# Four LayerNorm applications per batch computed by ScalarE instead of VectorE, in a fused attention and mixture-of-experts kernel

## The chip, the cores and the metric

The kernel runs on one core of a Trainium2 chip. The metric is the device time of one execution in microseconds (us). A core has TensorE (matrix products and transposes, results in PSUM), VectorE, ScalarE, GpSimd (engines for elementwise work; the profile calls them DVE, ACT and POOL) and SyncE, which here issues the DMAs. Each engine runs its own instructions in order; between engines the program orders the work with semaphores, so an engine that waits holds up everything behind it in its own queue.

## What is computed

The input x has 8 batches of 512 tokens of 128 features, all float32. With LN(x) = (x - mean) / sqrt(var + 1e-5) over the features of a token:

```python
x = x + LN(attn(LN(x)))
x = x + LN(moe(LN(x)))

def attn(x):                       # 16 heads of 8
    xn = rms_norm(x, ln1_w)
    q, k, v = xn @ Wq, xn @ Wk, xn @ Wv
    q, k = normalize(q), normalize(k)          # per head
    a = softmax(where(causal, (q @ k.T + bias) * scale, -1e6))
    y = (a @ v) @ Wo + x
    return relu(rms_norm(y, ln2_w) @ W1) @ W2 + y

def moe(x):                        # 8 experts, the best two per token
    p = softmax(x @ router.T)
    return sum over the top 2: p * (silu(x @ gate.T) * (x @ up.T)) @ down.T
```

The LayerNorms are applied with statistics per token. A token is a partition, so mean and reciprocal root are scalars per partition, and one application to a batch is four instructions, one for each 128 tokens (T = 4).

## The kernel before

A batch is a unit of work (NB = 8). The main loop has NB + 2 = 10 bodies; a body has NU = 20 slots, counted n = 0 to 19. In body b the attention of batch b runs: each slot computes a unit of scores on TensorE (`scores`, L558 to L568), takes their exponential on ScalarE (`exp_unit`, L801), multiplies them by a table of exponentiated biases on VectorE (slots 0, 2, 4 of each five, L357 to L365 and L1089) or GpSimd (slots 1 and 3), and sums the values on TensorE (`pv`, L576). Beside it, in the same body, runs the work behind the attention of batch b - 1 (out projection, second norm, hidden layer, LayerNorm and addition), the routing of batch b - 2, and the work ahead of the attention of batch b + 1 or b + 2.

The order of each engine's queue is written by hand in four tables, `PE_AT`, `ACT_AT`, `DVE_AT` and `POOL_AT`: each names a piece of work and the slot in which the engine takes it up. A negative number means a slot of an earlier body (-10 is slot 10 two bodies ahead of the batch's own). Within a slot the order is that of the code.

The pieces that the change concerns, for batch c:

- `statistics` (L990 to L1007) on VectorE: mean, variance and two reciprocal roots of the input x, for two batches at a time, in slot 10 of bodies 0, 2 and 4. A chain of some 45 small instructions.
- `xar` (L1015): XAR = (x - mean) * root, for the q, k, v products. VectorE, slot 10, two bodies ahead; TensorE transposes XAR in slot 15, ScalarE copies it to XART.
- `xa` (L1024): XA = (x - mean) * root of the plain LayerNorm, which is added to the out projection (L1111, Y). VectorE, slot 6 of body c + 1.
- `ln` (L1298): A = (A - mean) * root, A being what the attention block returns (L1117). VectorE, slot 16. Ahead of it VectorE takes A's statistics (`stats`, L1124 and L1127) and GpSimd the root (`inv_root`, L1397 and L1398, a power on four columns). Behind it, in the same slot, stand the addition to x (L1302) and the statistics of the sum, and in slot 13 of GpSimd's queue that sum's root.
- `xb` (L1309): XB = (x - mean) * root, the routed tokens' rows. VectorE, slot 18. TensorE transposes XB for the router (L651), GpSimd scatters the rows to DRAM.

What stands around them on ScalarE: the squares of Y (`ysq`, L928, slot 13 of a body), whose sums give the root of the second norm (`yroot`, GpSimd slot 12), which A (L1117) needs; the evacuation of the transposed out-projection input (YT, slot 6) and of the hidden layer (slots 9 to 12, L859); the copies of OS bank 0 (slot 15, L852) and of q and k with their squares (slots 16 and 17, L813 and L814).

In bodies 8 and 9 there are no more scores. Body 8 also turns the expert weights round (L673, L676, L348), and from its slot 15 on the first 16 of 72 expert tiles are worked off, one a slot (`step`); in body 8 `ln` stands in slot 18 and `xb` in slot 19 of VectorE's queue. Then comes a loop over the other 56 tiles, and a last stage that adds the two experts' rows, applies the last LayerNorm (Identity on ScalarE with a bias and a scale per token, L964, its bias and scale made on GpSimd, L1469 to L1472) and stores.

Of the kernel before, what the change touches and what calls it, by code (L numbers as in the profile page):

```python
# [18 lines left out]
ALU = mybir.AluOpType  # L19
# [6 lines left out]
P = 128  # L26
# [19 lines left out]
ACT_AT = (dict(val=3, seed=0, xt=-5, qk0=-4, qk1=-3, out0=15, out1=2, rx=1, rexp=16, yt=6, ysq=13, zt=8, h0=9, h1=10, h2=11, h3=12, xb2=5, part0=6, half0=8, last0=9, part1=10, half1=11, last1=12),  # L46
    dict(out1=3, rx=0, xb2=1, rexp=3, yt=6, zt=8, ysq=10, h0=9, h1=10, h2=11, h3=12))
DVE_AT = (dict(norm0=-2, norm1=0, norm2=1, xa=6, xar=-10, lg=1, top2=8, vsum=0, o0=2, o1=4, wo=6, ffn=12, ln=16, place=17, xb=18),
    dict(lg=2, top2=2, vsum=2, place=3, tab0=11, tab1=11, o0=4, o1=5, xa=6, wo=7, ffn=16, ln=18, xb=19))
# [20 lines left out]
def block_kernel(nc, x_d, ln1_d, wq_d, wk_d, wv_d, rel_d, scale_d, wo_d, ln2_d, w1_d, w2_d,  # L70
# [26 lines left out]
    with ExitStack() as ctx:  # L97
# [38 lines left out]
        RR0 = sb("RR0", [P, NT])  # L136
        NWA = sb("NWA", [P, P])
# [25 lines left out]
        NM = sb("NM", [P, 2, T])  # L163
        MH = sb("MH", [P, T])
# [64 lines left out]
        v2_const = sem("v2_const")  # L229
        xa_rdy = sem("xa_rdy")  # L230
# [25 lines left out]
        a_rstd = sem("a_rstd")  # L256
        x1_stat = sem("x1_stat")
# [535 lines left out]
        def _(act):  # L793
# [92 lines left out]
            act.preload_act_table_set("natural_log_exp_and_others")  # L886
            for k in range(4):
                pre_copy(0, k)
            root_seeds(0)
            for m in range(2):  # L890
                first_part(0, m)
                second_part(0, m)
                third_part(0, m)
            for k in range(3):
# [5 lines left out]
            for b in range(NB + 2):  # L900
                at = ACT_AT[b >= NB]
                for n in range(NU):
# [6 lines left out]
                    for m in range(2):  # L909
# [59 lines left out]
        def _(dve):  # L969
# [20 lines left out]
            def statistics(i0, n):  # L990
# [18 lines left out]
            def xar(b):  # L1009

                if b > 0:
                    dve.wait_ge(m0_full, USES0 * (b - 1) + 1)
                for t in range(T):
                    i = T * b + t
# [486 lines left out]
```

## Time and profile before

| | before |
|---|---|
| median of 3 runs | 692.33 us (692.32 to 693.89) |
| the profiled execution | 691.52 us |
| its span in the trace | 689.7 us |
| TensorE busy | 520.0 us, 75% |
| VectorE busy | 476.2 us, 69% |
| ScalarE busy | 373.8 us, 54% |
| GpSimd busy | 339.8 us, 49% |
| stages, from the span's start | preparation to 57, main loop to 516, rest of the expert tiles to 650, last stage to 690 |

The span is the time between the first and the last instruction in the trace. Busy shares are means over stages that are bound by different things. What bounds a stretch is read from the chain of waits: from the last instruction back to what released it, and so on. Start times are microseconds from the span's start; a duration of "x4" is from the first one's start to the last one's end. VectorE and ScalarE instructions overlap a little with their successors. PE is TensorE's matrix products, PEld its weight loads.

### The profile page before, as it was taken

To read this page: it belongs to the slowest core of one execution; us is meant where nothing else is said; L and a number is where in the kernel's file an instruction comes from. 1 tells how busy PE (TensorE), PEld (TensorE's weight loads), DVE (VectorE), ACT (ScalarE), POOL (GpSimd) and SP (SyncE) were. 2 spreads that over 40 slices of the span, in tenths; PEclk is the share of its full clock that TensorE was granted. 3 is DMA by queue.
4 is the path that set the end of the run, shared out by engine and by line. 5 is a ranking of instruction groups with operands and counts; after the bars stand their busy time and mean duration, and the time that the engine had idled before them with its cause. 6 is when DMAs were issued, how large, how long until landed. Compare 5 with 4: busy or idle time off the path is not lost.

```text
span 689.7 us, 13901 instructions
## 1 busy us (share of the span) xinstructions
PE 520.0 (75%) x4382; PEld 375.8 (54%) x4397; DVE 476.2 (69%) x1407; ACT 373.8 (54%) x810; POOL 339.8 (49%) x363
## 2 busy tenths in 40 slices
PE   1436597888688889689889688597885999999500
PEld 1213254555355556355546345377784999999500
DVE  6526878589998898996895885676754555555281
ACT  1355676768558557558567467153541555555242
POOL 4012533454575664464665674571473444444374
PEclk9999989999889979869879799679997999999855
DMA  6883230221311411301412400811121222222192
GB/s 169 101 182 111 71 114 24 92 70 48 112 51 54 128 34 68 121 28 55 127 36 72 129 24 4 265 47 39 45 82 51 61 61 66 59 61 61 49 248 76
DMA packets 50936, 56.81 MB, mean 82 GB/s; under 512 B 7580, under 2 KB 44847, under 8 KB 48448
## 3 DMA queue, kind: packets, MB, share of 16 engines
q1 hardware_dynamic: 46528, 47.64, 25.4%
q0 software_dynamic: 4352, 8.47, 3.7%
q8 instruction: 30, 0.49, 0.3%
q14 instruction: 26, 0.21, 0.1%
HBM read 38.24 MB, written 18.37 MB: 82 GB/s over the span
## 4 chain that ended last, share of the span: by engine, by line
PE 47%; DVE 34%; POOL 6%; issue 4%; DMA 4%; ACT 3%; SPq 1%; DVEq 0%; POOLq 0%; ACTq 0%
PE SC L695 13%; PE OA L705 6%; PE OA L576 6%; PE M L610 3%; PE M L645 3%; DVE STP L1124 2%; PE SC L558 2%; DVE arena L1089 2%; DVE QK L1076 2%; DVE arena L364 2%; PE M L624 2%; DVE XA L1024 1%; DVE PSEL L1166 1%; DVE SS L1056 1%; POOL RZ L1398 1%
## 5 line engine op out<-in xcount | busy, mean ns | idle before, releaser
L801 ACT ACTIVATE arena<-SC 128x1024 f32<-128x1024 f32 x160 | 162.8, 1028 | 90.9 <-PE SC L558 60.9
L576 PE MATMUL OA<-arena 128*32 128x256 f32 (+1 forms) x1536 | 103.5, 395 | 33.0 <-issue 30.7
L695 PE MATMUL SC<-XART,arena 128*128 128x128 f32 (+1 forms) x864 | 110.0, 278 | 5.3 <-DVE arena L1221 5.3
L1418 POOL DMA_INDIRECT ytok<-YS,XG x72 | 71.1, 987 | 82.4 <-ACT YS L875 74.8
L695 PEld LDWEIGHTS SC<-XART,arena 128*128 128x128 f32 (+1 forms) x864 | 102.0, 186 | 6.2 <-DVE arena L1221 6.2
L576 PEld LDWEIGHTS OA<-arena 128*32 128x32 f32 x1536 | 43.9, 120 | 80.2 <-issue 60.7
L1215 DVE TENSOR_TENSOR QK<-PF,SC 128x256 f32<-128x256 f32 (+1 forms) x144 | 44.2, 349 | 58.3 <-ACT PF L869 58.3
L357 POOL TENSOR_TENSOR arena<-arena 128x512 f32<-128x512 f32 x32 | 45.5, 1423 | 78.9 <-ACT arena L801 78.8
L1412 POOL DMA_INDIRECT slots<-XB,IDX x64 | 67.8, 1060 | 28.9 <-issue 21.3
L869 ACT ACTIVATE PF<-SC 128x256 f32<-128x256 f32 (+1 forms) x144 | 39.2, 324 | 70.5 <-PE SC L695 70.4
L705 PE MATMUL OA<-arena,QK 128*128 (+1 forms) x432 | 61.4, 279 | 0.8 <-DVE QK L1215 0.7
L558 PE MATMUL SC<-arena 72*128 72x512 bf16 x128 | 46.8, 459 | 13.1 <-DMA arena<-parts 12.4
L705 PEld LDWEIGHTS OA<-arena,QK 128*128 128x128 f32 (+1 forms) x432 | 55.2, 195 | 1.2 <-issue 1.2
L1221 DVE COPY arena<-arena 128x704 f32 x72 | 38.0, 528 | 20.3 <-issue 18.0
L364 POOL TENSOR_TENSOR arena<-arena 128x512 f32<-128x512 f32 x32 | 42.0, 1314 | 16.6 <-ACT arena L801 16.3
L1089 DVE TENSOR_TENSOR arena<-arena 128x1024 f32<-128x1024 f32 x32 | 40.9, 1278 | 1.8 <-ACT arena L801 1.8
L1397 POOL TENSOR_SCALAR RZ<-MVP 128x4 f32<-128x4 f32 x16 | 11.7, 730 | 53.2 <-DVE MVP L1127 53.2
L1391 POOL TENSOR_TENSOR arena<-arena,CF 128x512 f32<-128x512 f32 x16 | 18.4, 1167 | 38.0 <-ACT CF L897 38.0
L562 PE MATMUL SC<-arena 72*128 72x384 bf16 x128 | 36.7, 340 | 0.4 <-ACT arena L801 0.3
L645 PE MATMUL M<-ZT,W 128*128 128x512 f32 x64 | 33.9, 611 | 1.6 <-issue 1.0
L610 PE MATMUL M<-W,H1T 128*128 128x128 f32 x256 | 30.6, 277 | 3.2 <-ACT H1T L859 3.2
L364 DVE TENSOR_TENSOR arena<-arena 128x512 f32<-128x512 f32 x32 | 23.7, 741 | 13.4 <-ACT arena L801 13.3
(204 smaller groups left out, 1047.5 us busy)
## 6 DMA issues: line engine op xcount, KB each, us to landing
arena<-parts SPq DMA_DIRECT2D x96, 192.0 KB
parts<-PP SPq DMA_DIRECT2D x16, 384.0 KB, 2.5
XG<-slots SPq DMA_DIRECT2D x72, 65.0 KB, 1.9
arena<-ytok SPq DMA_DIRECT2D x16, 256.0 KB, 5.3
X<-in_L_attn_x SPq DMA_DIRECT2D x4, 512.0 KB, 4.8
arena<-toe SPq DMA_DIRECT2D x8, 256.0 KB, 10.4
out<-X SPq DMA_DIRECT2D x8, 256.0 KB, 2.3
arena<-in_L_ffn_down_w SPq DMA_DIRECT2D x1, 1408.0 KB, 6.6
```

The source lines that it names most:

```text
L357: return eng.tensor_tensor(v, v, tab, ALU.mult)
L364: return [eng.tensor_tensor(a, a, TAB[:, h0:h0 + 3:2, P:3 * P], ALU.mult), eng.tensor_tensor(z, z, TAB[:, h0:h0 + 3:2, P:2 * P], ALU.mult)]
L558: mm = pe.matmul(s[:, 512 * i:512 * i + 512], KS[0:ROWS, h, 0:P], QS[0:ROWS, h, :], start=True, stop=True)
L576: mm = pe.matmul(OA[32 * j:32 * j + 32, g // 2, q0:q0 + n], vals[:, t, 32 * h:32 * h + 32], probs(j), start=first, stop=last, skip_group_c ...
L610: mm = pe.matmul(M1[:, P * t:P * (t + 1)], H1T[:, c, P * t:P * (t + 1)], W2[:, c, :], start=c == 0, stop=c == HC - 1)
L645: mm = pe.matmul(M1[:, :], W1[:, P * c:P * (c + 1)], ZT[:, :], start=True, stop=True)
L695: mm = pe.matmul(SC[0:n, r % 2, 512 * m + P * c:512 * m + P * (c + 1)], WSEL[r % 2][:, I * m + i0:I * m + i0 + n], XGT[r % 2], start=True, ...
L705: mm = pe.matmul(OA[:, 0, 0:P], HTB[r % 2][0:n, P * c:P * (c + 1)], WALL[0:n, bass.ds(off + 2 * I + P * c, P)], start=c == 0, stop=c == NI ...
L801: act.activation(EB[u], SC[:, n % 2, :], ACT.Exp).then_inc(exp_done, 1)
L1089: dve.tensor_tensor(e, e, TAB[:, heads, P:3 * P], ALU.mult).then_inc(mul_dve, 1)
L1412: pool.indirect_dma_start(out=slots_d.ap(), out_offset=bass.IndirectOffsetOnAxis(ap=IDX[r][:, k, t:t + 1], axis=0), in_=XB[r][:, t, k, :], ...
L1418: pool.indirect_dma_start(out=ytok_d.ap(), out_offset=bass.IndirectOffsetOnAxis(ap=XG[r][:, D + 1:D + 2].bitcast(I32), axis=0), in_=YS[r], ...
```

## The change

The four applications are moved from VectorE to ScalarE, for all 8 batches. ScalarE computes Identity(x * scale + bias) with scale = root and bias = -mean * root, so the bias has to be made: on VectorE in `statistics` (tile NM0, two more small instructions a call), on GpSimd in `inv_root` (tile NMP: the mean times -1, then times the root; the semaphore that announces the root is raised behind them). XAR now stands in slot 13 of ScalarE's queue, XA in slot 5, ln in slot 15 (16 in body 8), xb in slot 18 (19 in body 8). VectorE keeps the addition of A to x and the statistics of the sum, in the slots that ln had, and waits there for the new semaphore `a_ln`.

```diff
-ACT_AT = (dict(... ysq=13, ..., last1=12),
-    dict(...))
-DVE_AT = (dict(..., xa=6, xar=-10, ..., ln=16, place=17, xb=18),
-    dict(..., xa=6, wo=7, ffn=16, ln=18, xb=19))
+ACT_AT = (dict(... ysq=13, ..., last1=12, xar=-7, xa=5, ln=15, xb=18),
+    dict(..., xa=5, ln=16, xb=19))
+DVE_AT = (dict(..., stat=-10, ..., x1=16, place=17),
+    dict(..., wo=7, ffn=16, x1=18))
...
@@ ScalarE
+            def norm(dst, src, nm, rs):
+
+                for t in range(T):
+                    ins = act.activation(dst[:, t, 0:D], src[:, t, :], ACT.Identity, bias=nm[:, t:t + 1], scale=rs[:, t:t + 1])
+                return ins
+
+            def xar(b):
+
+                act.wait_ge(st_rdy, 1 if b == 0 else 2 + b // 2)
+                if b > 0:
+                    act.wait_ge(m0_full, USES0 * (b - 1) + 1)
+                ts = slice(T * b, T * (b + 1))
+                norm(XAR, X[:, ts, :], NM0[:, 1, ts], RR0[:, ts]).then_inc(xar_rdy, 1)
+
+            def xa(b):
+
+                if b > 0:
+                    act.wait_ge(m1_free, drained(b, "wo"))
+                ts = slice(T * b, T * (b + 1))
+                norm(XA, X[:, ts, :], NM0[:, 0, ts], RS0[:, ts]).then_inc(xa_rdy, 1)
...
+                    if 2 <= due(PRE["xar"], b, n) < NB:
+                        xar(due(PRE["xar"], b, n))
                     for k, name in enumerate(("xt", "qk0", "qk1")):
                         if 2 <= due(PRE[name], b, n) < NB:
                             pre_copy(due(PRE[name], b, n), k)
+                    if 1 <= b <= NB:
+                        c = b - 1
+                        x1 = X[:, T * c:T * (c + 1), :]
+                        if n == at["xa"]:
+                            xa(c)
+                        if n == at["ln"]:
+                            act.wait_ge(a_rstd, c + 1)
+                            norm(A, A, NMP[:, 0, :], RZ[:, 1, :]).then_inc(a_ln, 1)
+                        if n == at["xb"]:
+                            act.wait_ge(x1_rstd, c + 1)
+                            if c >= 2:
+                                act.wait_ge(scattered[c % 2], 16 * 2 * T * (c // 2))
+                            norm(XB[c % 2][:, :, 0, :], x1, NMP[:, 1, :], RZ[:, 2, :]).then_inc(xb_rdy, 1)
...
@@ VectorE
+                mean = MV[:, i0:i0 + n, 0]
+                dve.scalar_tensor_tensor(NM0[:, 0, i0:i0 + n], mean, -1.0, rs, ALU.mult, ALU.mult)
                 link(dve.tensor_tensor(RR0[:, i0:i0 + n], w, rs, ALU.mult))
...
+                dve.scalar_tensor_tensor(NM0[:, 1, i0:i0 + n], mean, -1.0, RR0[:, i0:i0 + n], ALU.mult, ALU.mult).then_inc(st_rdy, 1)
...
-                        if n == at["ln"]:
-                            dve.wait_ge(a_rstd, c + 1)
-                            for t in range(T):
-                                last = dve.tensor_scalar(A[:, t, :], A[:, t, :], MVP[:, 0, t, 0:1], RZ[:, 1, t:t + 1],
-                                                         ALU.subtract, ALU.mult)
-                            link(last)
+                        if n == at["x1"]:
+                            dve.wait_ge(a_ln, c + 1)
                             x1 = X[:, T * c:T * (c + 1), :]
                             link(dve.tensor_tensor(x1, x1, A[:, :, :], ALU.add))
                             stats(x1, 1, x1_stat)
...
@@ GpSimd
-            def inv_root(k, src, scale, eps, done):
+            def inv_root(k, src, scale, eps, done, mean=None):
                 link(pool.tensor_scalar(RZ[:, k, :], src, scale, eps, ALU.mult, ALU.add))
-                pool.tensor_tensor(RZ[:, k, :], RZ[:, k, :], MH[:, :], ALU.pow).then_inc(done, 1)
+                ins = pool.tensor_tensor(RZ[:, k, :], RZ[:, k, :], MH[:, :], ALU.pow)
+                if mean is not None:
+                    link(pool.tensor_scalar(NMP[:, k - 1, :], mean, -1.0, None, ALU.mult))
+                    ins = pool.tensor_tensor(NMP[:, k - 1, :], NMP[:, k - 1, :], RZ[:, k, :], ALU.mult)
+                ins.then_inc(done, 1)
```

## Rows read from the trace of the kernel before

**Rows 1.** The page: busy us, share of the span and instructions of each engine.
```profile
PE 520.0 (75%) x4382; PEld 375.8 (54%) x4397; DVE 476.2 (69%) x1407; ACT 373.8 (54%) x810; POOL 339.8 (49%) x363
```

**Rows 2.** The page: the chain that ended last, shares by engine.
```profile
PE 47%; DVE 34%; POOL 6%; issue 4%; DMA 4%; ACT 3%; SPq 1%; DVEq 0%; POOLq 0%; ACTq 0%
```

**Rows 3.** Chain of waits in time, body 4 to 5: start us, us, what.
```profile
283.77 1.12 DVE A L1298 x4
...
299.57 3.76 DVE QK L1076 x4
...
303.48 1.13 PE M L624 x4
...
325.29 3.82 PE M L610 x32
...
329.14 1.14 DVE A L1117 x4
...
331.68 1.08 POOL RZ L1397
...
332.83 1.34 POOL RZ L1398
...
334.20 0.34 DVE A L1298
```

**Rows 4.** VectorE's groups by line and shape: count | busy us, mean ns | idle before.
```profile
L1024 DVE TENSOR_SCALAR XA<-X,MV,RS 128x128 f32<-128x128 f32 x32 | 26.3, 879 | 0.0
...
L1298 DVE TENSOR_SCALAR A<-A,MVP,RZ 128x128 f32<-128x128 f32 x32 | 8.9, 341 | 6.3 <-POOL RZ L1398 6.3
```

**Rows 5.** ScalarE's timeline, last stage: start us, us of the four together.
```profile
660.05 1.65 ACT L964 ACTIVATE arena<-arena,NM,RZ 128x128 f32<-128x128 f32 x4 [11.45 <-POOL NM L1472]
```

**Rows 6.** GpSimd's timeline, last stage: the mean negated, alone and beside VectorE.
```profile
658.20 0.24 POOL L1470 TENSOR_SCALAR NM<-MVP 128x4 f32<-128x4 f32 x1
...
662.57 0.56 POOL L1470 TENSOR_SCALAR NM<-MVP 128x4 f32<-128x4 f32 x1
```

**Rows 7.** ScalarE's timeline, body 5: first square, exp(16), q and k copy.
```profile
325.95 0.31 ACT L928 ACTIVATE YJ<-Y 128x128 f32<-128x128 f32 x1
...
333.08 1.04 ACT L801 ACTIVATE arena<-SC 128x1024 f32<-128x1024 f32 x1
334.05 0.60 ACT L813 ACTIVATE QK<-M 128x512 f32<-128x512 f32 x1
```

**Rows 8.** Chain of waits in time, behind body 1's statistics of the sum.
```profile
138.01 2.20 issue
...
147.93 1.43 DVE QK L1076 x4
```

**Rows 9.** GpSimd's timeline: root behind the squares, body 5; A's root, body 8.
```profile
327.31 0.19 POOL L1397 TENSOR_SCALAR RZ<-SSY 128x4 f32<-128x4 f32 x1 [4.62 <-ACT YJ L928]
327.58 1.04 POOL L1398 TENSOR_TENSOR RZ<-RZ,MH 128x4 f32<-128x4 f32 x1
...
477.55 1.53 POOL L1398 TENSOR_TENSOR RZ<-RZ,MH 128x4 f32<-128x4 f32 x1
```

**Rows 10.** VectorE's timeline, body 2: Y, end of the statistics, A.
```profile
158.62 0.69 DVE L1111 TENSOR_TENSOR Y<-M,XA 128x512 f32<-128x512 f32 x1
...
174.75 0.66 DVE L1007 TENSOR_TENSOR RR<-NWC,RS 128x8 f32<-128x8 f32 x1
...
177.41 1.12 DVE L1117 SCALAR_TENSOR_TENSOR A<-M,RZ,Y 128x128 f32<-128x128 f32 x4
```

**Rows 11.** TensorE's timeline: out projection of body 2, expert tile 2.
```profile
156.37 1.16 PE L636 MATMUL M<-WO,YT 128*128 128x128 f32 x8
...
478.14 1.99 PE L695 MATMUL SC<-XART,arena 128*128 128x128 f32 x12 [2.13 <-DVE arena L1221]
```

**Rows 12.** Stretches: PE, PEld, DVE, ACT, POOL busy (count), granted clock, DMA share, GB/s.
```profile
134.00:182.40 48.40, 40.81 (x384) 25.36 (x385) 43.51 (x130) 34.77 (x58) 21.55 (x20) 0.96 0.22 71
283.70:334.20 50.50, 42.16 (x352) 25.88 (x353) 41.57 (x102) 31.08 (x52) 28.64 (x30) 0.83 0.21 69
```

More of the change, by code:

```diff
@@ L229, in block_kernel @@
         v2_const = sem("v2_const")
+        st_rdy = sem("st_rdy")
         xa_rdy = sem("xa_rdy")
@@ L256, in block_kernel @@
         a_rstd = sem("a_rstd")
+        a_ln = sem("a_ln")
         x1_stat = sem("x1_stat")
@@ L886, in _ @@
             act.preload_act_table_set("natural_log_exp_and_others")
+            xar(0)
             for k in range(4):
@@ L893, in _ @@
                 third_part(0, m)
+            xar(1)
             for k in range(3):
@@ L1006, in statistics @@
                 rsqrt(w, a, u)
+                mean = MV[:, i0:i0 + n, 0]
+                dve.scalar_tensor_tensor(NM0[:, 0, i0:i0 + n], mean, -1.0, rs, ALU.mult, ALU.mult)
                 link(dve.tensor_tensor(RR0[:, i0:i0 + n], w, rs, ALU.mult))
-            def xar(b):
-                if b > 0:
-                    dve.wait_ge(m0_full, USES0 * (b - 1) + 1)
-                for t in range(T):
-                    i = T * b + t
-                    last = dve.tensor_scalar(XAR[:, t, :], X[:, i, :], MV[:, i, 0:1], RR0[:, i:i + 1], ALU.subtract, ALU.mult)
-                last.then_inc(xar_rdy, 1)
-            def xa(b):
-                if b > 0:
-                    dve.wait_ge(m1_free, drained(b, "wo"))
-                for t in range(T):
-                    i = T * b + t
-                    last = dve.tensor_scalar(XA[:, t, :], X[:, i, :], MV[:, i, 0:1], RS0[:, i:i + 1], ALU.subtract, ALU.mult)
-                last.then_inc(xa_rdy, 1)
+                dve.scalar_tensor_tensor(NM0[:, 1, i0:i0 + n], mean, -1.0, RR0[:, i0:i0 + n], ALU.mult, ALU.mult).then_inc(st_rdy, 1)
             dve.wait_ge(x_in[0], 16)
             statistics(0, T)
-            xar(0)
             dve.wait_ge(w_in, 16 * N_W)
@@ L1233, in _ @@
             statistics(T, HX - T)
-            xar(1)
             dve.wait_ge(bias_in, 16 * (P // COPIES + 2))
@@ L1259, in _ @@
                         norm_apply(due(PRE["norm2"], b, n))
-                    c = due(PRE["xar"], b, n)
-                    if 2 <= c < NB:
-                        if c % 2 == 0:
-                            dve.wait_ge(x_in[c // 2], 16)
-                            statistics(T * c, HX)
-                        xar(c)
+                    c = due(PRE["stat"], b, n)
+                    if 2 <= c < NB and c % 2 == 0:
+                        dve.wait_ge(x_in[c // 2], 16)
+                        statistics(T * c, HX)
                     if b >= 2:
@@ L1303, in _ @@
                             stats(x1, 1, x1_stat)
-                        if n == at["xb"]:
-                            dve.wait_ge(x1_rstd, c + 1)
-                            if c >= 2:
-                                dve.wait_ge(scattered[c % 2], 16 * 2 * T * (c // 2))
-                            for t in range(T):
-                                last = dve.tensor_scalar(XB[c % 2][:, t, 0, 0:D], X[:, T * c + t, :], MVP[:, 1, t, 0:1],
-                                                         RZ[:, 2, t:t + 1], ALU.subtract, ALU.mult)
-                            last.then_inc(xb_rdy, 1)
                     for i, lot in lots_at(b, n):
```

17 lines of the change are left out of this document (8 added, 9 removed).

## The prediction

> **What bounds the kernel now.** I read the page's busy shares first, then its chain shares, then the chain of waits in order of time, then each engine's timeline around the rows concerned. VectorE is busy for 476 of 690 us and ScalarE for 374 [rows 1], and the chain that ended last lies 47% on TensorE, 34% on VectorE and 3% on ScalarE [rows 2]. Read alone, that invites moving VectorE work to ScalarE. The chain in time shows what such a shift is worth. From the LayerNorm of A at 283.77 to 303.48 the chain stays on VectorE's queue; there TensorE's transpose of OS takes over, and to 329.14 it runs through TensorE's M1 work (out projection, hidden layer, the down product of 3.82 us), with ScalarE copies between. Then follow VectorE's A (1.14), its statistics, two small GpSimd operations (the power ends at 334.17) and the next LayerNorm of A at 334.20 [rows 3]. So a body of about 50 us has one stretch of some 20 us that VectorE bounds, one of some 26 us that TensorE bounds, and a serial hop from engine to engine of 5 us. The reader should see that an operation removed from VectorE is worth its time in the first stretch alone.
>
> **The four prices.** One set of four tensor_scalar takes VectorE 1.12 us (283.77 [rows 3]). For XA it takes 879 ns each, 3.5 us a set, because of the moment it falls in [rows 4]. ScalarE's same form, four Identities with bias and scale per token, ends 1.65 us after it starts [rows 5]; the next instruction can start some 0.1 us before that, so I count 1.56 us of ScalarE's queue. The two extra GpSimd operations (negate the mean, multiply by the root) do not stand in this loop; the final stage has the same pair, 0.24 us for one alone and 0.56 us where VectorE is busy beside it [rows 6]. With 0.1 us of waits between them I take 0.5 us a pair, near the row alone, since VectorE sits idle at that point; 1.2 us is the upper end. Nothing excludes a little less than 0.5, but not a gain, because both stand behind the power. A hop to ScalarE and back instead of a local order adds some 0.05 us.
>
> **ln(A) and the addition behind it.** Before, the LayerNorm starts 0.03 us after the power. After, it is 0.5 + 1.65 - 1.12 + 0.05 = 1.1 us longer, serial, in bodies 1 to 6: 6.6 us. In body 7 I count nothing: behind it, without another batch's scores, the xb set stands directly ahead of TensorE's router transposes, and its being computed sooner on ScalarE gives about as much back. VectorE has nothing else to do meanwhile.
>
> **What queues behind that wait on ScalarE.** In slot 15 ScalarE waits for the root, with OS bank 0, exp(16), the QK and square copies, and exp(17) behind it. Before, OS, exp(16) (333.08) and QK (334.05) ran beside the root and the LayerNorm [rows 7]. From the start of exp(16) to that of the QK copy is 0.97 us, and as much from there through the square to exp(17). After, OS (half an exp), exp(16), QK with its square, and exp(17) at full length stand behind ln: 0.5 + 0.97 + 0.97 + 1.03 = 3.5 us until exp(17) is done, while VectorE needs 2.1 us for addition and statistics (0.7 for the addition, as for that of Y over the same 512 columns in a later group, and 1.4 for the statistics, the time from A's end at 330.28 to GpSimd's first operation at 331.68 [rows 3]) before it wants exp(17). That is a new wait of about 1.35 us in the VectorE-bound stretch. What the change takes out of this stretch is the xb set, 1.1 us. Net +0.25 us in each of bodies 2 to 5. In bodies 1 and 6 this stretch is not bound by VectorE: the chain has a gap of 2.20 us there and passes over GpSimd's root and multiply to TensorE [rows 8], so they pay the second GpSimd pair instead, +0.5 us each.
>
> **xar in front of the squares.** ScalarE computes XAR in slot 13, in front of the four squares of Y. These squares start at 325.95 [rows 7], their root ends at 328.62 [rows 9] and A starts at 329.14 [rows 3]: 0.5 us of slack against 1.56 us. So A starts 1.05 us later in bodies 1, 3 and 5. In bodies 2 and 4 VectorE computes statistics for two more batches, which end at 175.41, and A starts at 177.41 [rows 10]. ScalarE now waits for them with the squares queued behind: 175.41 + 0.35 for the two new small operations + 1.6 for XAR + 1.25 for the squares + 1.4 for the root = 180.1, so A starts 2.6 us later. Before, the squares did not have to wait for the statistics. In body 0 and at the start XAR is on the chain: 0.35 + 0.52 = 0.85 us each. Where VectorE no longer does XAR, it was idle or ahead anyway.
>
> **xa.** In body 2 Y starts at 158.62 with no idle time ahead of it, straight behind VectorE's set [rows 10], while TensorE's product was ready at 157.53 [rows 11]. Two more bodies, 3 and 7, show the same pattern (1.2 and 0.6 us); in the others Y waits for TensorE and XA was covered. ScalarE now computes XA in slot 5, ahead of exp(6) and the copy of YT, and delays YT by 0.3 to 0.7 us there. Net gain 0.7 + 0.45 + 0.25 = 1.4 us.
>
> **Body 8.** The expert tiles begin in slot 15. ScalarE waits for A's root in slot 16, ahead of the copies and Silu of tile 1, and TensorE's tile 2 waits for one of those copies. The power ends at 479.08 [rows 9]; with the pair and ln ScalarE is free at 481.4. TensorE's tile 2, which started at 478.14 [rows 11], starts at about 481.7. VectorE, without its set, wins back 1.1 us at the addition, and xb in slot 19 blocks the next Silu again for 1.65 us. I take 3.0 us, between 1 and 5. The crowded ScalarE queue ahead adds 0.3.
>
> **The sum.** Start 0.85, body 0 0.85, body 1 1.05 + 1.1 + 0.5 = 2.65, body 2 2.6 + 1.1 + 0.25 - 0.7 = 3.25, body 3 1.05 + 1.1 + 0.25 - 0.45 = 1.95, body 4 3.95, body 5 2.4, body 6 1.6, body 7 -0.25, body 8 3.3. Together 20.6 us. The expert loop and the last stage do not change. The profiled execution took 691.5 us (span 689.7), 0.8 below the median: 691.5 + 20.6 = 712.1, as a median 713.
>
> **A rule weighed.** Beside VectorE's plain set of 1.12 us stand the 3.5 us of XA [rows 3, 4]. The Trainium skill (SBUF — State Buffer, Who interferes with whom) says that a VectorE instruction in a two-port mode and GpSimd exclude each other for a whole instruction, and ScalarE has its own port. By that rule the change also takes collisions away from what stays behind. The trace agrees for XA. It is the first rival.
>
> **Rivals.** (1) Faster, by relief of the VectorE and GpSimd collisions. Place: the QK normalization, 3.76 us for four [rows 3], which took 1.43 us behind body 1, where GpSimd was quiet [rows 8]. If the shift lets it run clear in bodies 2 to 5 (-2.3 each), with xb gone (-1.1 each), XA gaining 1.4 and the waits on ScalarE covered by that relief, then 15.2 us go and ln's 6.6 and the 1.7 of start and body 0 stay: 691.5 - 6.9, about 685. It decides where the relief in a body exceeds the 3.5 us of ln, squares and exp(17). Against it: the collisions come from GpSimd's own multiplies, which stay. The two may also cancel to within 0.3%. (2) The squares' delay is covered because the down product ends later as well: without 3 x 1.05 + 2 x 2.6 = 8.3 us, about 705. (3) TensorE waits longer and is granted less. It had 0.96 of its full clock over body 2 and 0.83 over the stretch of body 5 [rows 12]; the mean of such stretches is 0.89. If all fall to 0.83, some 24 us of TensorE work in each of 7 bodies get 7% longer: +12, about 725.
>
> That ScalarE must load its table for Identity beside Exp is no case of its own: Identity ran behind Silu without a load in front of it in the last stage [rows 5], and no row shows it beside Exp.
>
> **How the numbers follow.** Forecast as summed 62%; (2) 11%; (3) 15%; (1) 8%; cancelling 4%. The range of 700 to 726 leaves out (1) and the cancelling, 12%, and perhaps 5% beyond its upper end; within it lie the upper end of the GpSimd pairs (0.7 more at nine places, +6) and body 8's ends. Faster by over 0.3% (about what a measurement of this kernel can tell from no change): 8%; within: 4%; slower: 88%.
>
> **What would show it.** VectorE waits for ScalarE about 3 us or more at the addition in every body, and again some 1.3 us at the multiply behind the statistics. A (the down product's consumer) waits for GpSimd's root, not for TensorE. ScalarE shows waits for VectorE's statistics of 4 us or more in bodies 2 and 4. VectorE's busy time falls by more than the 35 us of XA and ln (26.3 and 8.9 [rows 4]), and the span grows all the same. I am wrong if the distance between the LayerNorms of A is not longer by 2 to 4 us in bodies 2 to 5, or if ScalarE reaches ln only after the root is ready.

## The result and the profile after

The changed kernel takes 711.6 us (707.0 to 713.8, 10 runs) against 692.9 us (689.8 to 695.6, 10 runs) of the kernel before on the same chip: a ratio of 1.026, 95% interval 1.023 to 1.029, so 18.8 us slower. The forecast was 713, with 700 to 726. The total was right to 1.4 us. Several of its terms were off by 2 to 3 us each, in both directions, and cancelled, so that a part of this closeness is luck.

The page of the changed kernel, profiled in an execution of 711.0 us: busy us, share and instructions of each engine, then the chain's shares, to be read against [rows 1, 2].

```profile
span 709.2 us, 13948 instructions
PE 539.5 (76%) x4382; PEld 385.1 (54%) x4397; DVE 423.5 (60%) x1289; ACT 419.6 (59%) x938; POOL 346.4 (49%) x395
PE 46%; DVE 24%; ACT 11%; POOL 7%; issue 6%; DMA 4%; SPq 1%; POOLq 0%; DVEq 0%; ACTq 0%
```

VectorE is busy for 52.7 us less, the two engines are now level at 60 and 59%, and the span is 19.5 us longer. In the chain VectorE fell from 34 to 24% and ScalarE rose from 3 to 11%: what left one engine's queue entered another's, at a higher price.

The moved sets as groups of ScalarE, then their neighbours on VectorE (count | busy us, mean ns | idle just before, and what ended most of it). The fourth set, XB, has 13.2 us as well:

```profile
L841 ACT ACTIVATE A<-A,NMP,RZ 128x128 f32<-128x128 f32 x32 | 13.2, 482 | 29.1 <-POOL NMP L1410 29.1
L841 ACT ACTIVATE XAR<-X,NM,RR 128x128 f32<-128x128 f32 x32 | 13.2, 485 | 24.2 <-DVE NM L1052 24.2
L841 ACT ACTIVATE XA<-X,NM,RS 128x128 f32<-128x128 f32 x32 | 13.1, 486 | 0.0
L1143 DVE SCALAR_TENSOR_TENSOR A<-M,RZ,Y 128x128 f32<-128x128 f32 x32 | 9.0, 344 | 31.2 <-POOL RZ L1407 22.9 <-PE M L614 8.3
L1319 DVE TENSOR_TENSOR X<-X,A 128x512 f32<-128x512 f32 x8 | 5.5, 690 | 21.5 <-ACT A L841 21.5
```

Four sets are 52.7 us of ScalarE, and ScalarE stands still for 29.1 us ahead of ln, with its own exponentials queued behind. VectorE waits 21.5 us at the addition, 3.08 us in each of bodies 1 to 7 and none in body 8. A now waits for GpSimd's root in five bodies; before, all its waits were for TensorE (20.9 us for the down product M). A set of four takes 1.65 us. The Trainium skill (ScalarE: Activation LUTs, What ACT_TABLE_LOAD costs) gives 186 ns plus 0.833 ns an element, 93 ns more for each scale or bias that is read from memory, and an overlap of 93 ns between neighbours; by that page four of 128 elements are an estimate of 1.64 us. The trace agrees.

The chain of waits in order of time, body 5 (start us, us, what), from XAR to the multiply behind the statistics. The same stretch of before is [rows 3, 7].

```profile
337.85 0.77 ACT XAR L841 x2
338.62 1.18 ACT YJ L970 x8
...
340.16 1.05 POOL RZ L1407
...
341.31 1.14 DVE A L1143 x4
...
345.00 1.33 POOL RZ L1407
346.33 0.22 POOL NMP L1409
...
346.63 0.21 POOL NMP L1410
...
347.26 1.25 ACT A L841 x3
348.51 0.48 ACT OS L877
348.99 0.91 ACT arena L805
349.90 0.48 ACT QK L817
350.38 0.49 ACT SQ L818
350.86 0.12 ACT EX L982
350.98 0.92 ACT arena L805
...
351.93 0.69 DVE arena L368
```

The reader should see two things. Ahead of A the squares (YJ) stand behind XAR. Behind A's root the chain does not go back to VectorE but walks through ScalarE's queue: ln, OS, exp(16), QK, its square, the router's exponential, exp(17). The two waits of VectorE on its own timeline (idle time before, in brackets):

```profile
348.54 0.69 DVE L1319 TENSOR_TENSOR X<-X,A 128x512 f32<-128x512 f32 x1 [3.08 <-ACT A L841]
...
351.93 0.69 DVE L368 TENSOR_TENSOR arena<-arena 128x512 f32<-128x512 f32 x1 [1.38 <-ACT arena L805]
```

The second was forecast at about 1.35 us and is 1.38.

### The profile page after: what moved, and what is told of

It is laid out like the page before. It is cut to its first block, busy times and chain, and to the rows that moved or that the text cites. A ratio compares the mean times of both kernels' runs of the same rounds, so it can differ in the third digit from the quotient of the medians.

```text
span 709.2 us, 13948 instructions
## 1 busy us (share of the span) xinstructions
PE 539.5 (76%) x4382; PEld 385.1 (54%) x4397; DVE 423.5 (60%) x1289; ACT 419.6 (59%) x938; POOL 346.4 (49%) x395
## 4 chain that ended last, share of the span: by engine, by line
PE 46%; DVE 24%; ACT 11%; POOL 7%; issue 6%; DMA 4%; SPq 1%; POOLq 0%; DVEq 0%; ACTq 0%
PE SC L699 13%; PE OA L709 6%; PE OA L580 6%; PE M L649 3%; POOL RZ L1407 2%; ACT arena L805 2%; PE SC L562 2%; DVE QK L1102 2%; PE M L614 2%; DVE arena L1115 2%; ACT A L841 1%; ACT XAR L841 1%; DVE SS L1082 1%; PE M L514 1%; PE M L528 1%
## 5 line engine op out<-in xcount | busy, mean ns | idle before, releaser
L580 PE MATMUL OA<-arena 128*32 128x256 f32 (+1 forms) x1536 | 106.2, 403 | 10.7 <-issue 5.8
L699 PE MATMUL SC<-XART,arena 128*128 128x128 f32 (+1 forms) x864 | 111.8, 281 | 2.5 <-DVE arena L1247 2.5
L699 PEld LDWEIGHTS SC<-XART,arena 128*128 128x128 f32 (+1 forms) x864 | 104.1, 189 | 3.2 <-DVE arena L1247 3.2
L1425 POOL DMA_INDIRECT slots<-XB,IDX x64 | 73.0, 1140 | 28.2 <-issue 22.6
L361 POOL TENSOR_TENSOR arena<-arena 128x512 f32<-128x512 f32 x32 | 42.8, 1336 | 68.5 <-ACT arena L805 66.4
L566 PE MATMUL SC<-arena 72*128 72x384 bf16 x128 | 39.1, 358 | 19.7 <-ACT arena L805 19.5
L368 POOL TENSOR_TENSOR arena<-arena 128x512 f32<-128x512 f32 x32 | 42.1, 1317 | 20.9 <-ACT arena L805 20.5
L1247 DVE COPY arena<-arena 128x704 f32 x72 | 37.9, 527 | 20.9 <-issue 18.5
L1400 POOL TENSOR_TENSOR arena<-arena,CF 128x512 f32<-128x512 f32 x16 | 16.4, 1047 | 40.4 <-ACT CF L924 40.4
L900 ACT ACTIVATE YS<-OA,XG 128x128 f32<-128x128 f32 x72 | 26.4, 367 | 11.8 <-PE OA L709 3.5
```

What stands on the lines that cost most here:

```text
L368: return [eng.tensor_tensor(a, a, TAB[:, h0:h0 + 3:2, P:3 * P], ALU.mult), eng.tensor_tensor(z, z, TAB[:, h0:h0 + 3:2, P:2 * P], ALU.mult)]
L580: mm = pe.matmul(OA[32 * j:32 * j + 32, g // 2, q0:q0 + n], vals[:, t, 32 * h:32 * h + 32], probs(j), start=first, stop=last, skip_group_c ...
L699: mm = pe.matmul(SC[0:n, r % 2, 512 * m + P * c:512 * m + P * (c + 1)], WSEL[r % 2][:, I * m + i0:I * m + i0 + n], XGT[r % 2], start=True, ...
L1425: pool.indirect_dma_start(out=slots_d.ap(), out_offset=bass.IndirectOffsetOnAxis(ap=IDX[r][:, k, t:t + 1], axis=0), in_=XB[r][:, t, k, :], ...
```

## The experiments

Twelve kernels were run. Four move one set each (the others stay on VectorE in their old slots), four mend or isolate a part, four combine or refine. Each was compared with the kernel before on the same chip, whose median was 692.8, 692.9 or 691.4 us there. What a mend gives back is told twice: by the medians, against the 711.6 us of the changed kernel, which was not measured again beside it, and by the two ratios to the kernel before, each difference of which is uncertain to about 4 us. Shifts read from traces are those of one execution of each kernel. A diff is against the changed kernel unless it says otherwise. Two strings, LN_ON and XB_ON, choose the engine of ln and xb batch by batch ("A" ScalarE, "V" VectorE with its old lines and slots); `stat` on VectorE without `xar` means the changed kernel's place for the statistics.

**XA alone.**

```diff
+LN_ON, XB_ON = "VVVVVVVV", "VVVVVVVV"
-                    if 2 <= due(PRE["xar"], b, n) < NB:
-                        xar(due(PRE["xar"], b, n))
...
+                        xar(c)                       # VectorE, behind statistics, slot 10
```

> XA alone goes to ScalarE, the other three applications stay on VectorE. Theory 1 (what costs is what queues behind ScalarE's waits, and the longer hop): nothing waits for XA on ScalarE, so -1.4 us against the kernel before (0 to -3). Theory 2 (ScalarE is slower for this work and becomes a bound, each application costs alike): a quarter of the whole loss, +4.7 us. Theory 3 (relief of the VectorE and GpSimd collisions decides): XA was the set that collided most, so -4 us or more.

693.1 us, ratio 0.9994 (0.997 to 1.002). The 1.4 us of gain is not seen, nor excluded (the interval is -2.2 to +1.4 us); the quarter of the loss and the 4 us of gain are. In its trace Y started 0.4 us earlier in body 2 and 0.5 to 1.0 us later in bodies 4 to 6. XA's 26.3 us [rows 4] were worth at most 2.2 us, because TensorE now ends the wait at Y in bodies 1 to 7.

**XAR alone.**

```diff
+LN_ON, XB_ON = "VVVVVVVV", "VVVVVVVV"
-                        if n == at["xa"]:
-                            xa(c)
...
+                        if n == 6:                   # VectorE
+                            xa(c)
```

> XAR alone goes to ScalarE, ahead of the squares of Y. Theory 1: 0.85 at the start and in body 0, 1.05 in bodies 1, 3 and 5, and 1.4 to 2.6 in bodies 2 and 4, where the squares queue behind the statistics: +8 us (7 to 10) against the kernel before. Theory 2: +4.7 us. Theory 3: near 0, since VectorE wins 1.1 us in each of six bodies.

696.2 us, ratio 1.007 (1.003 to 1.011): 3.4 us instead of 8. The interval, 2.4 to 7.6 us, holds the 4.7 of theory 2 as well, so the time of this run alone does not exclude it. Y to A was 1.14 us longer in bodies 1, 3 and 5 as expected, and 1.1 and 1.6 in bodies 2 and 4, where 1.4 to 2.6 was expected. In return the stretch from the addition to the copy of that batch's router logits (LG) was 1.5 to 2.3 us shorter in bodies 2, 3, 5 and 6. The QK normalization of body 5 shows it:

```profile
354.28 1.43 DVE L1093 TENSOR_TENSOR QK<-QK,RSQ 128x256 f32<-128x256 f32 x4
```

It ran clear, at 1.43 us instead of 3.75. (Clear means that none of its four instructions is held up; where one is, this text speaks of a collision.) So the relief of rival 1 is real, though not its total.

**ln alone.**

```diff
+LN_ON, XB_ON = "AAAAAAAA", "VVVVVVVV"
...
+                        xar(c)                       # VectorE, slot 10; xa(c) in slot 6
```

> ln(A) alone goes to ScalarE. Theory 1: the hop 1.1 us in six bodies (6.6), the new wait for exp(17) 1.35 us in bodies 2 to 5 (5.4) and body 8's stall (3 to 4): +15 us (12 to 17) against the kernel before. Theory 2: +4.7 us.

711.1 us, ratio 1.027 (1.022 to 1.032): 18.3 us, a little above the range. This one set carries the whole change. By its trace A to the addition is 1.02 us longer in seven bodies (7.1), the stretch behind the addition 1.0 to 1.8 us longer in each of bodies 2 to 5 (6.0, where VectorE's xb is still in it), and body 8 adds 3.6, of a shift of 19.6 in all.

**xb alone.**

```diff
+LN_ON, XB_ON = "VVVVVVVV", "AAAAAAAA"
...
+                        xar(c)                       # VectorE, slot 10; xa(c) in slot 6
```

> XB alone goes to ScalarE. Theory 1: VectorE's bounded stretch is 1.1 us shorter in bodies 2 to 5 (-4.4), a second GpSimd pair on the chain in bodies 1 and 6 (+1.0), body 8 about +0.5: -3 us (-5 to 0) against the kernel before. Theory 2: +4.7 us.

689.1 us, ratio 0.994 (0.992 to 0.996): 3.6 us faster than before, as theory 1 says. From the addition to LG was 1.0 us shorter in bodies 3 to 5. The four alone add up to +0.3 + 3.4 + 18.3 - 3.6 = 18.4, and the whole change is +18.8. The sum is uncertain to about 5 us, so no part can be seen to cost because of another. Stretch by stretch the parts do not add: from the addition to LG over bodies 1 to 6 the four kernels shift by -0.1, -8.2, +5.8 and -5.0 us, and the whole change by +3.5. What stood in one stretch came back in another.

**The pairs alone.** Against before: the four sets stay on VectorE, and GpSimd computes the two bias operations, which nobody reads.

```diff
+link(pool.tensor_scalar(NMP[:, k - 1, :], mean, -1.0, None, ALU.mult))
+ins = pool.tensor_tensor(NMP[:, k - 1, :], NMP[:, k - 1, :], RZ[:, k, :], ALU.mult)
+ins.then_inc(done, 1)
```

> The kernel before, with the two extra GpSimd operations behind each of the roots of A and of the sum; nobody reads their result, all four applications stay on VectorE. Theory 1: 0.5 us in bodies 1 to 6 behind A's root and 0.5 us more in bodies 1 and 6: +4 us (3 to 5) against the kernel before; if the pair collides with VectorE, up to +9.

698.5 us, ratio 1.011 (1.006 to 1.015): 5.6 us by the medians, 3.9 to 10.7 by the ratio, for 32 instructions on four columns. A to the addition is 0.50 us longer in each body, exactly the price taken. The stretch behind the addition is also 0.5 us longer in each of bodies 1 to 5, and not in 1 and 6 alone as expected (in body 6 it is 0.3 shorter): the second pair shifts GpSimd's work against VectorE's, and PSEL takes 2.38 us instead of 1.87.

**The squares ahead of XAR.**

```diff
-                    if 2 <= due(PRE["xar"], b, n) < NB:
-                        xar(due(PRE["xar"], b, n))
...
                         ins.then_inc(ssy_rdy, 1)
+                    if 2 <= due(PRE["xar"], b, n) < NB:
+                        xar(due(PRE["xar"], b, n))
```

> The changed kernel, with ScalarE's XAR behind the squares of Y in the same slot, not ahead of them. The same work on the same engines. Theory 1: A no longer waits for the root in bodies 1, 3 and 5 (-3.2) nor, behind the statistics, in bodies 2 and 4 (-2.5 to -5): -6 us (-5 to -8) against the changed kernel, about 705.5. Theory 2 (load of ScalarE): no change.

702.4 us, ratio 1.016 (1.012 to 1.021): by the medians 9.2 us given back, by the ratios (1.026 less 1.016) 6.8, against 6 expected. A in body 5 is released by TensorE again:

```profile
331.17 1.13 DVE L1144 SCALAR_TENSOR_TENSOR A<-M,RZ,Y 128x128 f32<-128x128 f32 x4 [4.21 <-PE M L615]
```

All five waits for GpSimd's root ahead of A are gone (20.9 us, all for TensorE). The step is right; in the traces Y to A is 7.3 us shorter than in the changed kernel over bodies 1 to 5.

**ln one slot later**, so that OS, exp(16) and the QK copy come first.

```diff
-xa=5, ln=15, xb=18
+xa=5, ln=16, xb=18
```

> The changed kernel, with ScalarE's ln one slot later (16), behind exp(16) and the q and k copy, while GpSimd's root is still being made. Theory 1: exp(17) no longer has that work ahead of it behind ln, so VectorE's new wait of 1.35 us in bodies 2 to 5 goes and ln itself is not later: -5 us (-4 to -6.5) against the changed kernel. Theory 2: no change.

702.1 us, ratio 1.015 (1.010 to 1.019): by the medians 9.5 us given back, by the ratios 8.0, against 5 expected. In body 5 the addition waits as long as in the changed kernel (3.08 us; in bodies 2 and 4 it comes 1.3 us later), and what follows it in bodies 3 to 5 is shorter by 3 us each, not by 1.35. The first line below is that wait, the second the QK normalization, which takes 3.22 us in the changed kernel:

```profile
344.53 0.69 DVE L1320 TENSOR_TENSOR X<-X,A 128x512 f32<-128x512 f32 x1 [3.08 <-ACT A L842]
...
358.71 1.43 DVE L1103 TENSOR_TENSOR QK<-QK,RSQ 128x256 f32<-128x256 f32 x4
```

Of these 3 us, 1.38 are the wait at the multiply, which is gone, and 1.8 the QK normalization running clear.

**Body 8 back.** ln and xb of the last batch on VectorE in slots 18 and 19.

```diff
+LN_ON, XB_ON = "AAAAAAAV", "AAAAAAAV"
```

> The changed kernel, with ln and xb of body 8 alone back on VectorE. Theory 1: ScalarE's expert tiles no longer stand behind the wait for the root: -4 us (-3 to -5.5) against the changed kernel. Theory 2: two of 32 sets, -1.2 us.

703.2 us, ratio 1.016 (1.011 to 1.021): by the medians 8.5 us given back, by the ratios 6.8. In its trace A of body 8 starts 12.8 us later than before and the kernel ends 12.4 us later; in the changed kernel these are 12.8 and 19.5. TensorE's tile 2 in this kernel and then, in the changed kernel, ln, tile 2 and xb:

```profile
490.93 1.95 PE L700 MATMUL SC<-XART,arena 128*128 128x128 f32 x12 [2.12 <-DVE arena L1248]
```

```profile
492.24 1.65 ACT L841 ACTIVATE A<-A,NMP,RZ 128x128 f32<-128x128 f32 x4 [5.30 <-POOL NMP L1410]
...
494.19 0.45 PE L690 MATMUL M<-IDN,XG 128*128 128x128 f32 x1 [5.49 <-ACT XART L889]
494.43 2.77 PE L699 MATMUL SC<-XART,arena 128*128 128x128 f32 x12
...
502.70 1.65 ACT L841 ACTIVATE XB<-X,NMP,RZ 128x128 f32<-128x128 f32 x4 [1.48 <-POOL NMP L1410]
```

ScalarE waits 5.30 us for the root, and TensorE waits 5.49 us for a copy of 0.25 us behind it. Tile 2 is 3.5 us later than A's shift explains. Not all of the 7 us is the two sets: in the changed kernel tiles 9 and 10 lose 1.7 us at a lower granted clock (0.79 from 518 to 526 us, against 1.00), and five of the eight kernels here that have no set of ln or xb on ScalarE in body 8 lose 1.6 us on the same two tiles. This kernel is one of the three that do not.

**Three mends together.**

```diff
+LN_ON, XB_ON = "AAAAAAAV", "AAAAAAAV"
-xar=-7, xa=5, ln=15, xb=18),
+xar=-7, xa=5, ln=16, xb=18),
...
                         ins.then_inc(ssy_rdy, 1)
+                    if 2 <= due(PRE["xar"], b, n) < NB:
+                        xar(due(PRE["xar"], b, n))
```

> The changed kernel with three mends at once: XAR behind the squares, ln in slot 16 behind exp(16) and the QK copy, ln and xb of the last batch on VectorE. Alone they gave back 9.2, 9.5 and 8.5 us. Theory 1 (each takes away a wait of its own, and the waits lie one behind another): they add, 711.6 - 27.2 = 684 us. Theory 2 (the first two give back the same thing, the VectorE and GpSimd collisions and the clock of the same stretches, and only the waits proper add): 711.6 - 8.5 for body 8, - 9.5 for the slot, - 6.4 for the squares (3 x 1.14 + 1.3 + 1.7) without the rest = 687, and if the waits too cover each other 692 to 695. What stays in either case is the hop, 1.1 us in six bodies.

692.2 us, ratio 1.000 (0.998 to 1.003). That is the 692 to 695 that theory 2 gave in case the waits cover each other, and 8 us from theory 1. By the ratios it is less clear: the separate gains are 21.6 us (each uncertain to about 4) and together 17.9, so that the mends share a part of their gain is likely and not shown by the times alone. The trace has two places for it. The QK normalization of bodies 4 and 5 is not clear, though nothing waits for the squares:

```profile
335.57 0.69 DVE L1327 TENSOR_TENSOR X<-X,A 128x512 f32<-128x512 f32 x1 [3.40 <-ACT A L842]
...
349.80 3.23 DVE L1103 TENSOR_TENSOR QK<-QK,RSQ 128x256 f32<-128x256 f32 x4
```

The other place is the hop. A to the addition is 1.3 us longer than before in bodies 1, 3 and 5, 1.0 in bodies 6 and 7, but 2.5 and 3.2 in bodies 2 and 4, together 11.8 us in place of the 7.2 of the changed kernel. ScalarE now comes to ln 1.5 and 2.2 us after the root is ready there, since the q and k copy ahead of it waits for TensorE, as in body 4:

```profile
282.00 0.60 ACT L818 ACTIVATE QK<-M 128x512 f32<-128x512 f32 x1 [2.13 <-PE M L529]
```

**ln back on VectorE**, the rest kept.

```diff
+LN_ON, XB_ON = "VVVVVVVV", "AAAAAAAV"
...
                         ins.then_inc(ssy_rdy, 1)
+                    if 2 <= due(PRE["xar"], b, n) < NB:
+                        xar(due(PRE["xar"], b, n))
```

> The changed kernel with ln on VectorE for all batches, XAR behind the squares on ScalarE, XA on ScalarE, xb on ScalarE for seven batches (the last on VectorE). Theory 1 (the ln set alone is what costs, the others are worth their VectorE time once nothing waits behind them): before 692.9 + 1.7 (start and body 0) - 3.6 (xb) - 1.4 (XA) - 2.3 x 3 (QK normalization clear in bodies 2, 3, 5 as in the run with XAR alone) - 1 (last batch) = 682 us. Theory 2 (the collisions went only because the shift of A moved VectorE against GpSimd): without the squares' delay they come back, 692.9 + 1.7 - 3.6 - 1 = 690 us.

685.5 us, ratio 0.992 (0.990 to 0.995): 5.9 us faster than before, the best of all kernels, between the two theories (682 and 690, reckoned from 692.9; before took 691.4 on this chip). The way from A's root to xb, on VectorE and then ScalarE:

```profile
329.56 1.12 DVE L1323 TENSOR_SCALAR A<-A,MVP,RZ 128x128 f32<-128x128 f32 x4 [0.90 <-POOL RZ L1423]
330.72 0.69 DVE L1327 TENSOR_TENSOR X<-X,A 128x512 f32<-128x512 f32 x1
```

```profile
335.04 1.65 ACT L842 ACTIVATE XB<-X,NMP,RZ 128x128 f32<-128x128 f32 x4 [0.78 <-POOL NMP L1426]
336.59 1.00 ACT L806 ACTIVATE arena<-SC 128x1024 f32<-128x1024 f32 x1
```

The LayerNorm of A waits 0.90 us, the addition not at all, and only one exponential stands directly behind the set on ScalarE. The kernel differs from the one with three mends in one thing apart from ln's slot, ln's engine for seven batches, and that is 6.7 us. By the traces it is A to the addition, 11.8 us shorter over bodies 1 to 7, less 3.0 us that the stretch from the addition to LG is longer, and smaller shifts elsewhere.

**XAR alone behind the squares.**

```diff
+LN_ON, XB_ON = "VVVVVVVV", "VVVVVVVV"
...
                         ins.then_inc(ssy_rdy, 1)
+                    if 2 <= due(PRE["xar"], b, n) < NB:
+                        xar(due(PRE["xar"], b, n))
...
+                        if n == 6:                   # VectorE
+                            xa(c)
```

> XAR alone on ScalarE, but behind the four squares of Y. Theory 1 (the squares' delay was the cost, 3 x 1.14 + 1.3 + 1.7 = 6.4 us, and the relief of 2.3 us in bodies 2, 3 and 5 comes from VectorE having less to do): 696.2 - 6.4 = 690 us. Theory 2 (the relief comes from the shift and goes with it): 692.9 + 0.85 at the start + 0.85 in body 0 = 694.6 us, and the QK normalization takes 3.2 us or more in bodies 2, 3 and 5 again.

691.9 us, ratio 1.002 (1.000 to 1.004); the profiled execution took 696.4 and was the longest of twelve. Without the squares' delay a part of the relief was gone too. The QK normalization of body 5 and of body 4:

```profile
349.63 3.76 DVE L1093 TENSOR_TENSOR QK<-QK,RSQ 128x256 f32<-128x256 f32 x4
```

```profile
299.82 1.43 DVE L1093 TENSOR_TENSOR QK<-QK,RSQ 128x256 f32<-128x256 f32 x4
```

It collided in bodies 2, 3 and 5 (3.22, 3.75, 3.76) and was clear in body 4, where it had collided in the kernel with XAR ahead of the squares (3.77): the reverse of that run, as theory 2 says, with a total between the theories (690 and 694.6). In these two kernels, with the same work on each engine, which bodies are clear is decided by when VectorE and GpSimd meet. GpSimd's timeline beside the two lines above, body 5 and then body 4:

```profile
350.47 1.28 POOL L369 TENSOR_TENSOR arena<-arena 128x512 f32<-128x512 f32 x1
351.69 0.74 POOL L370 TENSOR_TENSOR arena<-arena 128x256 f32<-128x256 f32 x1
```

```profile
301.76 1.29 POOL L369 TENSOR_TENSOR arena<-arena 128x512 f32<-128x512 f32 x1
```

In body 5 the two multiplies fall into the normalization, in body 4 the multiply begins 0.5 us behind its end. All fourteen traces agree on this. Of 70 QK normalizations (bodies 1 to 5) 43 are held up. In each of them one instruction of the four takes 2.2 to 2.75 us instead of 0.42, a multiply of GpSimd runs during it, and it ends 0.3 us after one of these multiplies has ended. Of the 27 clear ones 23 have no such multiply beside them, and in four one begins in the last 0.3 us.

**xb for seven batches only.**

```diff
+LN_ON, XB_ON = "VVVVVVVV", "AAAAAAAV"
...
+                        xar(c)                       # VectorE, slot 10; xa(c) in slot 6
```

> xb alone on ScalarE, for the first seven batches; the last batch's stays on VectorE. With xb on ScalarE for all eight, A of body 8 started 5.1 us earlier than before, while the span was shorter by 2.3 us only. Theory 1 (the set in slot 19 blocks the Silus of the expert tiles there and costs 2.8 us): 689.1 - 2.8 = 686.3 us, the tiles of body 8 shifted by as much as A. Theory 2 (the loss lies in the stages behind and has nothing to do with that set): 689 us, the tiles of body 8 shifted as before.

688.7 us, ratio 0.996 (0.994 to 0.998). That is no more gain than with all eight (intervals 0.992 to 0.996 and 0.994 to 0.998), so theory 1 falls: the set in slot 19 costs nothing that the times can show, and 0.8 us by the traces (tiles 5 and on). Both profiles lose about 3 us against before between A of body 8 and the end, and so does that of the kernel with three mends, which, like this one, has no set on ScalarE in body 8. The stretch with the tiles from 494 us on tells part of it (us, busy times of PE, PEld, DVE, ACT, POOL, then the granted clock), before and three mends:

```profile
494.00:516.00 22.00, 19.08 (x167) 18.49 (x166) 13.17 (x52) 11.50 (x35) 13.80 (x14) 1.00 0.25 74
```

```profile
494.00:518.00 24.00, 20.57 (x164) 19.78 (x162) 13.30 (x52) 12.16 (x37) 14.09 (x16) 0.93 0.25 73
```

The profiled execution of before had TensorE's full clock there and the other did not, for 1.5 us more of busy TensorE. The loss is on tiles 9 and 10 again, 1.6 us there and as much in the kernel with xb for seven batches. The rest of the 3 us was not traced.

## Why the prediction held, and where not

Shifts of events against before, in profiled executions. Terms in us. The last column is a second reading of the same thing: the kernel with body 8 back has the changed kernel's instructions up to body 8.

| term | predicted | changed kernel | body 8 back |
|---|---|---|---|
| start and body 0 | 1.7 | 1.5 | -0.8 |
| hop, A to the addition, bodies 1 to 6 | 6.6 | 6.2 | 6.2 |
| squares behind XAR, bodies 1, 3, 5 | 3.15 | 3.4 | 3.4 |
| the same, bodies 2 and 4 | 5.2 | 3.0 | 4.3 |
| from the addition to LG, bodies 1 to 6 | 2.0 | 3.5 | 2.8 |
| body 7: hop and stretch | 0 | -0.3 | -0.3 |
| XA, and LG to Y | -1.4 | -4.5 | -2.9 |
| so far: A of body 8 | 17.25 | 12.8 | 12.8 |
| body 8, from A to the loop | 3.3 | 5.8 | 0 (undone) |
| loop and last stage | 0 | 0.9 | -0.4 |
| sum | 20.6 | 19.5 | 12.4 |

The two columns tell which terms one trace can size. The hop, the squares in bodies 1, 3 and 5 and body 7 come out alike. The start, bodies 2 and 4, and LG to Y differ by 1.4 to 2.3 us with the same instructions, so the figures below for these say where the time lay in one execution, and no more.

**The start** has a part that repeats: the first QK normalization begins at 27.8 us in every kernel with XAR on ScalarE and at 27.05 before, near the 0.85 taken. Up to Y of body 1 the kernels with the changed kernel's start then read between -2.0 and +2.6 us, so the 1.5 does not bear out the 1.7.

**The hop** was right in size and in kind: 1.02 us in bodies 1 to 7 of every kernel with ln on ScalarE in slot 15, with the pair at 0.50. In body 8 A to the addition was 3.16 us longer, since VectorE comes to the addition late there, without a wait.

**The squares** were right in bodies 1, 3 and 5 (1.14 or 1.15; zero when they went first). In bodies 2 and 4 the mechanism was there, and the size was off. ScalarE waits for the statistics with the squares queued behind:

```profile
286.33 1.65 ACT L841 ACTIVATE XAR<-X,NM,RR 128x128 f32<-128x128 f32 x4 [3.86 <-DVE NM L1052]
```

But VectorE's statistics ended 15.7 and 16.1 us after Y, and 16.8 before, two small operations more included: fewer of their instructions were held up. XA has no part in it, for with XAR alone on ScalarE and XA ahead of Y as before they ended at 15.5 and 16.0. With body 8 back they ended at 15.7 and 17.5, and with the squares first at 17.3 and 17.7. So the step that was off is the end of VectorE's queue, taken from one trace of before, while it moves by about 2 us from trace to trace. The waits are 3.51 and 3.86 us, just short of the 4 that I had named as a sign. (The terms of the prediction for body 2 add up to 180.0, not 180.1; the 2.6 is right.)

**From the addition to LG** the net of +0.25 us was nearly right in bodies 3 to 5 (+0.3 each), which is the difference of two larger things, 1.38 us of wait and 1.1 us of xb. It is also helped by things that were not forecast: in body 4 five VectorE instructions take 0.5 to 1.2 us more or less than before (the QK normalization 0.55 less), and nearly cancel. Bodies 1 and 2 were missed (+1.9 and +1.0 for 0.5 and 0.25). Body 1's excess has a place: two exponentials stand behind xb on ScalarE, TensorE's value products wait for them, and XB's transposes stand behind those. The transposes start 4.5 us after XB is done; before, it was 3.1.

```profile
145.05 1.64 ACT L841 ACTIVATE XB<-X,NMP,RZ 128x128 f32<-128x128 f32 x4
146.59 1.93 ACT L805 ACTIVATE arena<-SC 128x1024 f32<-128x1024 f32 x2
```

I had listed what queues behind ln and had not done so for xb. The two single runs bear it out in size: in body 1 ln alone adds 0.6 us and xb alone 1.0. That the transposes wait for just these exponentials is read from the order of the queue; no run took them away. There is a rival that no run excludes: TensorE is busy all the time between XB and the transposes in both kernels, at a granted clock of 0.56 now and 0.67 before, and over the whole stretch at 0.68 and 0.88.

**LG to Y** was the large miss: in this trace 3 us more gain than the step on XA allowed, in that of body 8 back 1.5. The stretch ahead of Y in bodies 5 and 6, before and then after (us, busy times, then the granted clock, DMA share and GB/s):

```profile
303.25:313.81 10.56, 10.21 (x66) 6.38 (x67) 8.50 (x17) 4.79 (x6) 5.97 (x7) 0.59 0.04 13
353.68:362.99 9.31, 8.96 (x66) 5.44 (x67) 8.50 (x17) 4.57 (x6) 5.64 (x6) 0.68 0.04 14
```

```profile
316.55:324.84 8.29, 7.29 (x74) 4.62 (x67) 5.14 (x13) 5.86 (x10) 5.08 (x5) 0.92 0.05 16
367.19:375.62 8.43, 7.31 (x70) 4.67 (x67) 5.00 (x13) 5.86 (x10) 6.03 (x5) 0.89 0.05 16
```

TensorE is busy for 97% of the first stretch at 0.59 of its clock: mostly the lower of its two levels, 1.2 GHz. At 0.92 the same work takes 7.29 us instead of 10.21. The prediction had these stretches bound by TensorE, priced only VectorE's set in others, and took TensorE's speed as given; here the clock rose. Rival 3 looked at the clock and expected the opposite sign. The rise is not the change's own, though: with body 8 back, the same instructions ran through the stretch of body 5 at 0.65.

```profile
314.12:324.00 9.88, 9.34 (x66) 5.81 (x67) 5.09 (x13) 5.99 (x10) 7.37 (x7) 0.65 0.04 14
```

Nor did the low level go away. From A to the addition the granted clock had been 1.00 in bodies 2 and 4 and was 0.76 and 0.50 in the changed kernel. What decides where the low level falls is not settled. The kernel with ln in slot 16 has it at 1.00 there, and it is the one whose stretch behind the addition is shortest (15.5 against 18.7 us); XA alone, where VectorE's set is gone as well, kept 0.60.

**Body 8** was sized at 3.3 us and took 5.8, and 6.7 to the end; undoing it gave back 7 to 8.5. The first half of the step was right (tile 2 at 3.6 us late, measured 3.5). What failed is the 1.1 us that VectorE should win back at the addition: it is off the path, since the tiles carry the chain. From tile 5 on the tiles are 4.0 us later than A's shift explains, and 2.95 with ln alone on ScalarE, so xb in slot 19 added 1.0. These 4.0 us stand against the 3.3 of the forecast. The other 1.7 us are tiles 9 and 10 at a lower clock, which no step of the prediction has and which kernels without a set in body 8 show too.

**Where I said I would be wrong:** if the distance between the LayerNorms of A did not grow by 2 to 4 us in bodies 2 to 5. It grew by 3.3, 3.7, 2.3 and 0.2. So for body 5 the sign failed: 0.3 us behind the addition and 1.1 of the squares were there, against forecasts of 0.25 and 1.05, the hop too, and the stretch from LG to Y, 2.3 us shorter, gave them back. With body 8 back the same distances grew by 2.8, 3.4, 2.9 and 1.8, so the sign itself, read from one execution, was too sharp. The total stayed right because body 8 cost 2.5 us more, the loop and the last stage 0.9 and the stretch from the addition to LG 1.5, against 3.1 less in LG to Y and 2.2 less for the squares. That these met is luck.

**The rivals.** Rival 2 (the squares' delay is covered) is refuted: 7 to 9 us came back when they went first. Rival 3 (a lower clock, +12) came only in part: the mean clock is 0.87 against 0.89, but from Y to A, where TensorE sets the pace, it is 1.00 in both kernels. From the addition to LG in bodies 2 to 5 it fell from 0.75 to 0.83 down to 0.68 to 0.71, where it costs little: the stretch is 18.65 us in all four bodies, as in bodies 2 to 4 with body 8 back at 0.68 to 0.73. Rival 1's relief of collisions was seen in several kernels, worth 1.5 to 2.3 us a body, but only in bodies where the shift happens to fit, and in the changed kernel hardly: QK took 3.2 us there instead of 3.8. For an instruction like these, a product of two tensors, the Trainium skill (SBUF — State Buffer, Who interferes with whom) has another clause than the one weighed in the prediction: with two inputs in SBUF it contends with a GpSimd instruction that reads SBUF. The 43 held normalizations and the 23 with no multiply beside them agree with it; no run here took GpSimd's multiplies away.

## What to carry to other kernels

Price a move to an idler engine by what is queued behind it there, not by the two busy shares: of four equal sets, the one that waits for a late root ahead of exponentials cost 18.3 us, one read 3.4, one nothing and one gave 3.6. Where an operation's input and its consumer sit on the same engine, leave it there; the hop was 1.0 us a body, and neither of the two slots tried removed it. Put moved work whose input has long been there behind what others wait for: XAR behind the squares cost 0 to 0.4%, and ahead of them 0.3 to 1.1%. Do not add up the gains of several mends where they may relieve the same collisions. And before a difference between two traces is explained, read a third one with the same instructions in that stretch, where there is one.

## What was not expected of the hardware

- GpSimd's small operations are dear in a serial place: two on four columns are 0.50 us on the path, and 32 of them alone made the kernel 5.6 us slower (3.9 to 10.7 by the ratio).
- The QK normalization takes 1.43 us or 3.2 to 3.8 us for the same four instructions, and in all 43 cases where it is long a multiply of GpSimd runs during the held instruction. A shift of 1 to 2 us elsewhere decides it, in both directions: of bodies 2 to 5, one kernel was clear in 2, 3 and 5 and its twin in 4 only.
- TensorE's granted clock in one stretch of 8 to 11 us ranged from 0.58 to 1.00 between kernels with the same TensorE work in it, and was 0.92 and 0.65 in two kernels with the same instructions up to there. 0.59 against 0.92 is 2.3 us in that stretch. A comparison of two profiles by stages carries this; the ratios above, over 4 to 12 executions of each changed kernel, average over it.
